# Attention core: query copied to PSUM, one buffer for the value products, and the weight multiplied by the reciprocal first

### What does this kernel compute?

```python
qkvw = x @ w_qkvw                       # x after a layer norm; split into q, k, v, w by group
q, k, v = (shp(q), shp(k), shp(v))      # 64 batches, 16 x 16 attention, head dimension 2
scores = q @ k.swapaxes(-2, -1) * scale
attn = jax.nn.softmax(scores, axis=-1)
o = (attn @ v).swapaxes(1, 2).reshape(B, S, dim)
return o * w.reshape(B, S, dim) @ w_out
```

### What was edited?

The query is copied by ScalarE into PSUM (`asks`, beside `vals` in one tile `near`), and the first product reads it there. `v0` and `v1` become one buffer `v`; each matmul over the value products takes 128 columns of either half of it, 256 in all. GpSimd makes its value products in two portions of 8 keys, four operations instead of two, and TensorE starts after the first portion. In `finish` the weight is multiplied by the reciprocal first, and the sums in PSUM by that, in three operations instead of four. The last unit is taken out of the loop.

```diff
-V0_DVE = 4
+V0_DVE, V_CUT = 4, 8
...
-        v0, v1 = sb("v0", [P, PART]), sb("v1", [P, PART])
+        v = sb("v", [P, 2, PART])
...
-        vals = ps("vals", [P, NF * PAIR, AH])
+        near = ps("near", [P, 2, NF, AH])
+        vals, asks = near[:, 0, :, :], near[:, 1, :, :]
...
-            with engine.Fori(2, UNITS) as m:
+            with engine.Fori(2, UNITS - 1) as m:
                 for part in range(2):
                     unit(m, part, 2)
+            for part in range(2):
+                unit(UNITS - 1, part, 2)
...
-                    for kind, (src, ready) in enumerate(((e[:, part, :], s.e_ready), (v0[:, :], s.w0_ready), (v1[:, :], s.w1_ready))):
-                        pe.wait_ge(ready, n + 1)
-                        for g in range(AH):
-                            if kind == 1 and g == V0_DVE:
-                                pe.wait_ge(s.w0_rest, n + 1)
-                            last = nc.tensor.matmul(sum_ps[:, part, kind * ROW:(kind + 1) * ROW], k.ident[:, :],
-                                                    src[:, g * ROW:(g + 1) * ROW], start=g == 0, stop=g == AH - 1)
+                    pe.wait_ge(s.e_ready, n + 1)
+                    for g in range(AH):
+                        nc.tensor.matmul(sum_ps[:, part, 0:ROW], k.ident[:, :], e[:, part, g * ROW:(g + 1) * ROW],
+                                         start=g == 0, stop=g == AH - 1)
+                    pe.wait_ge(s.w0_ready, n + 1)
+                    for g in range(AH):
+                        if g in (0, V_CUT):
+                            pe.wait_ge(s.w_ready, 2 * n + 1 + g // V_CUT)
+                        last = nc.tensor.matmul(sum_ps[:, part, ROW:3 * ROW].rearrange("p (j r) -> p j r", r=ROW), k.ident[:, :],
+                                                v[:, :, g * ROW:(g + 1) * ROW], start=g == 0, stop=g == AH - 1)
...
+                def keep_asks(m, part):
+                    nc.scalar.activation(asks[:, part * PF:(part + 1) * PF, :], feature(m, part, 0, 0), ACT.Copy).then_inc(s.asks_ready, 1)
...
-                    exponentials(m, part)
+                    if part or behind:
+                        act.wait_ge(s.w0_ready, 2 * m + part)
+                    else:
+                        act.wait_ge(s.p0_ready, 1)
                     if part == 0:
                         keep_values(m)
+                        keep_asks(m, 1)
+                    elif not isinstance(m, int) or m + 1 < UNITS:
+                        keep_asks(m + 1, 0)
+                    exponentials(m, part)
...
-                    nc.vector.tensor_tensor(cube(score[:, :]), as_query(feature(m, part, 0, 0)), as_key(feature(m, part, 1, 0)),
-                                            ALU.mult).then_inc(s.p0_ready, 1)
+                    dve.wait_ge(s.asks_ready, 2 * m + part + 1)
+                    nc.vector.tensor_tensor(cube(score[:, :]), as_query(asks[:, part * PF:(part + 1) * PF, :]),
+                                            as_key(feature(m, part, 1, 0)), ALU.mult).then_inc(s.p0_ready, 1)
...
-                    Chain(dve, s.fin_own, n).link(nc.vector.reciprocal(rz[:, :], sum_ps[:, part, 0:ROW]))
-                    nc.vector.tensor_tensor(on[:, :, :], sum_ps[:, part, ROW:3 * ROW].rearrange("p (k r) -> p k r", k=2),
-                                            rz[:, :].unsqueeze(1).broadcast_to([P, 2, ROW]), ALU.mult).then_inc(s.r_ready, 1)
-                    dve.wait_ge(s.r_ready, 2 + n + 1)
+                    ch = Chain(dve, s.fin_own, 2 * n)
+                    ch.link(nc.vector.reciprocal(rz[:, :], sum_ps[:, part, 0:ROW]))
...
+                    ch.link(nc.vector.tensor_tensor(rw[:, :, :].rearrange("p j (f h) -> p j f h", h=AH), weight,
+                                                    rz[:, :].rearrange("p (f h) -> p f h", h=AH).unsqueeze(1).broadcast_to(by_pair), ALU.mult))
...
-                    for j in range(2):
-                        at = part * PF * PAIR + j
-                        nc.vector.tensor_tensor(ow[:, :, at:at + PAIR * PF - 1:PAIR], on[:, j, :].rearrange("p (f h) -> p h f", h=AH),
-                                                feature(m, part, 3, j).rearrange("p f h -> p h f"), ALU.mult).then_inc(s.ow_ready, 1)
+                    nc.vector.tensor_tensor(ow[:, :, at:at + PF * PAIR].rearrange("p h (f j) -> p j f h", j=PAIR),
+                                            sum_ps[:, part, ROW:3 * ROW].rearrange("p (j f h) -> p j f h", j=PAIR, h=AH),
+                                            rw[:, :, :].rearrange("p j (f h) -> p j f h", h=AH), ALU.mult).then_inc(s.r_ready, 1)
...
-                    value_product(nc.gpsimd, v0, part, feature(m, part, 2, 0), slice(V0_DVE, AH)).then_inc(s.w0_rest, 1)
-                    value_product(nc.gpsimd, v1, part, feature(m, part, 2, 1), slice(0, AH)).then_inc(s.w1_ready, 1)
+                    for keys in (slice(0, V_CUT), slice(V_CUT, AH)):
+                        value_product(nc.gpsimd, 1, part, feature(m, part, 2, 1), keys)
+                        value_product(nc.gpsimd, 0, part, feature(m, part, 2, 0), slice(max(V0_DVE, keys.start), keys.stop))\
+                            .then_inc(s.w_ready, 1)
```

More of the change, by code:

```diff
@@ L2097, in attention_layer @@
         p1, e = (sb(n, [P, 2, PART]) for n in ("p1", "e"))
-        v0, v1 = sb("v0", [P, PART]), sb("v1", [P, PART])
+        v = sb("v", [P, 2, PART])
         top = sb("top", [P, ROW])
         rz = sb("rz", [P, ROW])
-        on = sb("on", [P, 2, ROW])
+        rw = sb("rw", [P, 2, ROW])
         ow = sb("ow", [P, AH, NF * PAIR])
@@ L2109, in attention_layer @@
         s.p0_ready, s.p1_ready, s.s_ready, s.top_ready, s.s2_ready = sems("p0_ready p1_ready s_ready top_ready s2_ready")
-        s.e_ready, s.w0_ready, s.w0_rest, s.w1_ready = sems("e_ready w0_ready w0_rest w1_ready")
+        s.e_ready, s.w0_ready, s.w_ready, s.asks_ready = sems("e_ready w0_ready w_ready asks_ready")
         s.sum_psum, s.r_ready = sems("sum_psum r_ready")
-        s.fin_own, s.ow_ready, s.written, s.read, s.bt_psum = sems("fin_own ow_ready written read bt_psum")
+        s.fin_own, s.written, s.read, s.bt_psum = sems("fin_own written read bt_psum")
         s.bt_ready, s.o_psum, s.x_done, s.vals_ready = sems("bt_ready o_psum x_done vals_ready")
@@ L2129, in cube, with value_product @@
             return x.rearrange("p (g f h) -> p g f h", f=PF, h=AH)
-        def value_product(ops, out, part, source, keys):
+        def value_product(ops, j, part, source, keys):
             value = source[:, :, keys].rearrange("p f h -> p h f").unsqueeze(3).broadcast_to([P, keys.stop - keys.start, PF, AH])
-            return ops.tensor_tensor(cube(out[:, :])[:, keys], cube(e[:, part, :])[:, keys], value, ALU.mult)
+            return ops.tensor_tensor(cube(v[:, j, :])[:, keys], cube(e[:, part, :])[:, keys], value, ALU.mult)
         def unit_loop(engine, unit):
@@ L2197, in keep_values @@
                 def keep_values(m):
-                    act.wait_ge(s.w0_ready, 2 * m)
                     at = 2 * NF * PAIR
-                    nc.scalar.activation(vals[:, :, :], qkvw[:, ds(m, 1), at:at + NF * PAIR, :].rearrange("p m f h -> p (m f) h"),
+                    nc.scalar.activation(vals[:, :, :], qkvw[:, ds(m, 1), at:at + NF * PAIR - 1:PAIR, :].rearrange("p m f h -> p (m f) h"),
                                          ACT.Copy).then_inc(s.vals_ready, 1)
+                def keep_asks(m, part):
+                    nc.scalar.activation(asks[:, part * PF:(part + 1) * PF, :], feature(m, part, 0, 0), ACT.Copy).then_inc(s.asks_ready, 1)
                 def unit(m, part, behind):
@@ L2205, in unit @@
                         copy_back(m - 2)
-                    exponentials(m, part)
+                    if part or behind:
+                        act.wait_ge(s.w0_ready, 2 * m + part)
+                    else:
+                        act.wait_ge(s.p0_ready, 1)
                     if part == 0:
                         keep_values(m)
+                        keep_asks(m, 1)
+                    elif not isinstance(m, int) or m + 1 < UNITS:
+                        keep_asks(m + 1, 0)
+                    exponentials(m, part)
+                keep_asks(0, 0)
                 unit_loop(act, unit)
@@ L2238, in first_value @@
                     dve.wait_ge(s.vals_ready, m + 1)
-                    value_product(nc.vector, v0, part, vals[:, part * PF * PAIR:(part + 1) * PF * PAIR:PAIR, :], slice(0, V0_DVE)).then_inc(s.w0_ready, 1)
+                    value_product(nc.vector, 0, part, vals[:, part * PF:(part + 1) * PF, :], slice(0, V0_DVE)).then_inc(s.w0_ready, 1)
                 def finish(m, part):
@@ L2244, in finish @@
                     dve.wait_ge(s.sum_psum, n + 2)
-                    Chain(dve, s.fin_own, n).link(nc.vector.reciprocal(rz[:, :], sum_ps[:, part, 0:ROW]))
-                    nc.vector.tensor_tensor(on[:, :, :], sum_ps[:, part, ROW:3 * ROW].rearrange("p (k r) -> p k r", k=2),
```

(18 more changed lines are left out.)

### Where does the old version spend its time?

One profiled execution on the slowest core, in us unless ns is written; L12 is line 12 of the kernel. 1 busy time (PEld: TensorE's weight loads), 2 busy tenths in 40 slices (PEclk: granted clock), 3 DMA queues, 4 the chain that ended last, 5 costly groups with the idle time before them and its releaser, 6 DMA issues. The chain is left out here.

```text
span 1809.4 us, 22746 instructions
## 1 busy us (share of the span) xinstructions
PE 1203.0 (66%) x7110; PEld 979.0 (54%) x7110; DVE 1271.6 (70%) x2468; ACT 789.2 (44%) x1572; POOL 905.6 (50%) x724
## 2 busy tenths in 40 slices
PE   3619993078788888767199940366656889864665
PEld 2517882066666666656178830244434888863444
DVE  4727773578778778646267735699757999957994
ACT  3408884355554555533088844234243111113331
POOL 3744774334333333316637651266514988934563
PEclk9959996579887888765599975588768999987887
DMA  5774763000000000001547731000000010110001
GB/s 153 264 250 171 247 241 99 23 1 1 0 0 0 0 0 0 1 1 47 197 160 248 247 115 47 0 1 1 1 7 0 13 18 17 23 23 1 0 1 47
DMA packets 75309, 120.59 MB, mean 67 GB/s; under 512 B 28784, under 2 KB 52192, under 8 KB 68320
## 3 DMA queue, kind: packets, MB, share of 16 engines
q1 hardware_dynamic: 63168, 98.93, 17.0%
q0 software_dynamic: 9984, 20.73, 3.3%
q10 hardware_dynamic: 2080, 0.02, 0.1%
HBM read 79.79 MB, written 39.85 MB: 66 GB/s over the span
## 5 line engine op out<-in xcount | busy, mean ns | idle before, releaser
L815 POOL DMA_INDIRECT moe_z<-moe_arena x184 | 205.2, 1115 | 148.3 <-DVE moe_arena L790 105.6
L783 DVE TENSOR_TENSOR moe_rounded<-moe_arena,moe_rounded 128x512 fp32r<-128x512 f32 x184 | 129.7, 705 | 62.5 <-ACT moe_arena L751 56.3
L628 POOL DMA_INDIRECT moe_xg<-moe_arena,route_idx x128 | 124.0, 969 | 63.6 <-issue 36.9
L2134 POOL TENSOR_TENSOR attn_v<-attn_e,attn_qkvw 128x1536 f32<-128x1536 f32 (+1 forms) x32 | 136.9, 4298 | 31.7 <-ACT attn_e L2191 19.0
L1585 POOL TENSOR_TENSOR ssm_l_aul<-ssm_upto,ssm_l_al 128x1024 fp32r<-128x1024 f32 x32 | 89.3, 2808 | 95.8 <-DVE ssm_l_al L1463 95.8
L2157 PE MATMUL attn_sum<-attn_v,const_ident 128*128 128x128 f32 x1024 | 125.0, 285 | 16.2 <-DVE attn_v L2134 14.0
L2157 PEld LDWEIGHTS attn_sum<-attn_v,const_ident 128*128 128x128 f32 x1024 | 122.2, 201 | 18.2 <-DVE attn_v L2134 15.6
L751 ACT ACTIVATE moe_arena<-moe_banks,moe_w 128x512 f32<-128x512 f32 x184 | 125.2, 683 | 0.0
L1746 PE MATMUL fp_g_ps<-fp_wg,fp_xqt 128*128 128x352 f32 x128 | 72.1, 656 | 64.0 <-DVE fp_h L1871 52.3
L750 ACT ACTIVATE moe_rounded<-moe_banks,moe_w 128x512 fp32r<-128x512 f32 x138 | 95.2, 690 | 41.6 <-PE moe_banks L703 27.9
L2191 ACT ACTIVATE attn_e<-attn_score 128x2048 f32<-128x2048 f32 x16 | 30.0, 1877 | 184.7 <-DVE attn_score L2231 184.7
(11 more groups left out here) (331 smaller groups left out, 3972.3 us busy)
## 6 DMA issues: line engine op xcount, KB each, us to landing
moe_w<-moe_wpack SPq DMA_DIRECT2D x46, 1032.0 KB, 5.1
moe_arena<-moe_xg SPq DMA_DIRECT2D x46, 264.0 KB, 4.7
moe_wpack<-moe_rounded SPq DMA_DIRECT2D x8, 1024.0 KB, 4.8
moe_arena<-moe_z SPq DMA_DIRECT2D x16, 512.0 KB, 3.8
moe_xg<-moe_arena SPq DMA_DIRECT2D x24, 264.0 KB, 5.0
moe_arena<-in_L_ffn_w_dram SPq DMA_DIRECT2D x16, 256.0 KB, 5.8
moe_z<-moe_arena POOLq DMA_INDIRECT x184, 3.3
moe_xg<-moe_arena,route_idx POOLq DMA_INDIRECT x128
```

Of the source, the lines that this page charges most:

```text
L628: nc.gpsimd.indirect_dma_start(m.xg[:, :], bass.IndirectOffsetOnAxis(ap=idx[:, j, i:i + 1], axis=0), rows[:, j, i, :], None).then_inc(m.sc ...
L783: nc.vector.tensor_tensor(hl[:, i, :], h[:, i, :], hh[:, i, :].bitcast(FP32), ALU.subtract).then_inc(m.hl_ready, 1)
L815: nc.gpsimd.indirect_dma_start(m.z[:, :], bass.IndirectOffsetOnAxis(ap=xb[:, b % XBUFS, i, D:D + 1].bitcast(INT32), axis=0), orow[:, b % O ...
L2134: return ops.tensor_tensor(cube(out[:, :])[:, keys], cube(e[:, part, :])[:, keys], value, ALU.mult)
```

### How long did it take before?

| what | value |
|---|---|
| time, median of 3 runs | 1817.4 us (1814.75 to 1818.25) |
| the profiled execution's own time | 1811.14 us |
| its span in the trace | 1809.4 us |
| busy over the whole span: PE, DVE, ACT, POOL | 1203.0, 1271.6, 789.2, 905.6 us |
| from 1416 to 1576 us, busy PE, DVE, ACT, POOL | 139.41, 156.74, 26.02, 142.51 us of 160 us |
| line 2157, PE, matmuls that sum value products, x1024 | 125.0 us |
| line 2157, PE, matmuls that sum exponentials, x512 | 63.7 us |
| line 2134, POOL, value products of 2048 and of 1536 elements | 79.8 and 57.7 us |
| line 2218, DVE, first product, shortest, median, longest of 16 | 2290, 4539 and 6008 ns |

### What was predicted before the run?

The ring of GpSimd and TensorE was to bound a unit: 12.4 + 13.0 = 25.4 us against 28.04 us, 2.6 us for each of eight units, 21 us, about 24 us with first and last units; 1793 us, between 1779 and 1806 us.

### Did it help?

The edit saved 1.6% of the run time.

| | before | after |
|---|---|---|
| time, median | 1817.83 us (1814.75 to 1821.91, 4 runs) | 1788.64 us (1786.91 to 1789.51, 4 runs) |
| the profiled execution's own time | 1811.14 us | 1789.43 us |
| its span | 1809.4 us | 1787.7 us |

The ratio is 0.9837, with a 95% interval of 0.9816 to 0.9858: 29.2 us are gone.

The account below looks back on a forecast made before the run.

Parts of the forecast that it names:

- First product: VectorE's first product in each half of a unit: all at about 2.3 us, some 2.3 us less per unit.
- TensorE's wait and slow sums: TensorE's 2.42 us wait for VectorE's small value product, and its 9.04 us sums against 7.31 us, would go.
- Wider matmuls and finishing: Sums by 256 columns: from 7.31 us to perhaps 7.1 us; finish in three operations instead of four: even, nothing gained.
- The ring of GpSimd and TensorE: GpSimd's value products and TensorE's sums, each awaiting the other, set the unit: 12.4 and 13.0 us, together 25.4 us.
- the projection back: TensorE's work in the half that projects back: 2.1 us, beside 3.74 us and 7.2 us, 13.0 us in all.
- The strongest way to the other side: GpSimd's four smaller operations, held up by VectorE, take over 10 us: unit 29 us, 1825 us; chance of slower 0.03.

### Why was the prediction right?

The forecast was 1793 us, between 1779 and 1806 us; the kernel took 1788.64 us against 1817.83 us.

**The main cause.** VectorE's first product read two operands from SBUF, and in that form it and GpSimd's value products excluded each other for whole instructions. With the query in PSUM it no longer waits, nor does GpSimd. The kernel before with the query's copy alone (and what the copy needs) took 1787.67 us, all of the gain; the kernel after with that copy back in SBUF, and all the rest of the change in place, took 1810.13 us. VectorE was busy nearly throughout before and after, so the time went where its instructions became shorter: over six units the first products took 47.1 us before and 27.6 us after, 3.25 of the 4.33 us by which a unit fell on average.

**First product, right.** The prediction held that the slow first products (4.6 us in one half of a unit) come from the two engines sharing something when both read two SBUF operands, and that all would fall to about 2.3 us. All 16 now take 2278 to 2341 ns, where the median was 4539 ns. It did not say what kind of sharing, and it took the fast half for one in which GpSimd is not at its value products. GpSimd is at them in both halves; in the fast one VectorE starts first, and GpSimd waits (4.80 us for an operation of 2.93). The rows show that each waits for the other's instruction to end: with the copy in SBUF, GpSimd's first operation kept its 2.0 us while the product beside it took 4.10 us, and GpSimd's next one took 3147 in place of 1111 ns.

**TensorE's wait and slow sums: gone, but not what the time came from.** The prediction tied TensorE's wait of 2.42 us, and its sums of 9.04 us after it, to the late value product of VectorE. Both are gone; the value sums take 7.07 and 7.43 us. In the slow sums before, the granted clock was 0.62 for 4.5 us after the wait; it is 1.00 throughout a unit now. VectorE did not wait for TensorE in that unit, though, and with the query's copy back in SBUF a unit took 27.45 us at a clock of 1.00.

**Wider matmuls and finishing, right in the result.** The forecast gave the matmuls of 256 columns 7.1 us in place of 7.31 us, and counted the finishing as even. Measured were 7.07 and 7.43 us for the matmuls. With the old finishing put back the kernel took 1789.79 us, with the old sums and GpSimd's old two operations put back 1784.52 us: neither part moves the time.

**The ring of GpSimd and TensorE, the limit that was not one.** The prediction let a ring set the unit: GpSimd writes value products, TensorE sums them, and only then may GpSimd write the next. It kept the value products at about 8.7 us in each half and came to 25.4 us, 2.6 us gained. (The 2.1 us that it gives to the projection back stand in no row: the matmuls there took 0.60 and 1.16 us.) The value products fell to 7.0 us, because they had themselves been waiting for VectorE's product: the lock cost both engines, and the prediction took it off one of them. The ring then no longer sets the pace: in one half GpSimd waits 1.05 us for the exponentials, which follow VectorE. VectorE, with 23.6 us busy of 24.2 us, sets the unit at 24.15 us; TensorE, with 23.0 us, lies close behind. The prediction's own count pointed there: VectorE "is never idle", and 2.3 us taken from 28.04 us leave it 25.7 us, more than the ring's 25.4. That a wrong limit gave a time only 4 us too long is in part luck: the two counts happened to lie close together. On average a unit fell by 28.40 - 24.07 = 4.33 us, not 2.6 us.

**A second meeting that it missed.** In the unit of 28.04 us, VectorE's two last products of the finishing took 2.06 us in one half and 0.70 us in the other. Both operands lie in SBUF there too, and the first of the two, 1.77 us long where the shortest of its kind takes 0.37 us, ended 0.25 us after GpSimd's second score product, which ran until 1542.81 us:

```profile
1538.91 3.90 POOL L2280 TENSOR_TENSOR attn_p<-attn_qkvw 128x2048 f32 x1
...
1541.29 1.77 DVE L2253 TENSOR_TENSOR attn_ow<-attn_on,attn_qkvw 128x128 f32<-128x128 f32 x1
```

Together with 2.33 us from the first products these 1.4 us make up nearly all of the 3.89 us between that unit and one of after. On average they are worth less: over six units these products took 13.9 us before, and 8.5 us with the query's copy alone changed, 0.9 us a unit. The order of finishing is not what removed it: with the old finishing put back they take 0.68 and 0.67 us in the two halves of a unit. There GpSimd's second score product ended at 1500.74 us, 0.39 us before they started, and the two did not meet.

**The strongest way to the other side** was four smaller operations on GpSimd that take over 10 us and a unit of 29 us. They take 7.0 us, 0.3 us more than two large ones (6.73 us), and even with the lock in force they took 9.05 us.

### What carries over to other kernels?

When an elementwise operation of VectorE has one duration in some executions and about twice that in others, look at what GpSimd does at that moment, and add up the ends: if one engine's operation ends an undisturbed duration after the other's, they exclude each other, and both engines pay. Moving one of VectorE's two operands into PSUM, by a copy on an engine that idles, removed it here. When a lock is taken out of the sum, take it out on both sides, and look at every instruction of the same form (here the last products of the finishing). Then add up again each engine that is never idle, before another is named as the limit.

### What did the runs show of the hardware beyond that?

VectorE's addition of the two score products, with one operand in PSUM and one in SBUF, took 2284 to 2299 ns in all 16 cases before, also where GpSimd worked on SBUF beside it.

A shorter instruction on GpSimd made a single meeting cheaper, but not the kernel. With the query in SBUF and GpSimd's first operation of 1024 in place of 1536 elements, the slow first products of the steady part took between 3.52 and 4.13 us in place of 4.5 to 5.0. But none was undisturbed any more, and twelve took 46.3 us against 47.1 us. That kernel was 9 us faster than the one before (1810.13 against 1819.4 us) mostly because its finishing took less time, 14.6 against 19.0 us over six units. Whether that comes from the new order of finishing or from the moment at which GpSimd runs, no run separates.
